# A mixture-of-experts loop: down weights as two 2 KB rows a partition, and transposes of contiguous blocks

## The chip, the cores and the metric

The kernel runs on one core of one Trainium2 chip. The metric is device time in microseconds (us) of one execution. Before the change it is 655.71 us, the median of 3 runs (650.53 to 657.73).

## What is computed

One transformer layer over 16 sequences of 128 tokens, width 512: an embedding lookup with trained corrections, attention with 32 heads of 16, and a mixture of 64 experts of which each token takes 8. The part that matters here, cut from the reference:

```python
logits = x @ gate_weight.T
topk_w, topk_idx = top_k(softmax(logits), 8)
topk_w = topk_w / sum(topk_w)
g = ragged_dot(sorted_tokens, w_gate, group_sizes)
u = ragged_dot(sorted_tokens, w_up, group_sizes)
out = ragged_dot(silu(g) * u, w_down, group_sizes)
y = sum(outs * topk_w[:, :, None], axis=1)
```

`w_gate` and `w_up` are 64 matrices of 512 x 192 and `w_down` 64 of 192 x 512, all float32. An expert's result is the sum over its 192 activated columns, so any order of these columns is right as long as `w_down`'s rows come in the same order.

## The kernel before

The kernel finds the distinct tokens, packs them into tiles of 128, and runs embedding, attention and routing once for each packed tile. Meanwhile it writes, for every expert, a list of its tokens. After that comes the loop that the change touches, lines 1276 to 1311 on TensorE. A tile is up to 128 tokens of one expert; the loop takes four tiles a turn (`Fori` over `quads`).

TensorE's work for tile g, in program order: it waits for `hid_ready` and transposes the activated rows of tile g (line 1301, two transposes of 128 x 96); gate and up of tile g + 1 (line 1285, four accumulating matmuls of 384 columns, in the profile eight instructions); the transposes of the gathered rows of tile g + 2 (line 1272, four, after waiting for the gather); then down of tile g (line 1308, two accumulating matmuls of 96 rows and 512 columns each, in the profile four instructions). ScalarE applies silu and copies the gathered transposes out of PSUM. VectorE multiplies silu, up and the token's weight into `hid` (line 1025), copies the transposed `hid` out of PSUM (line 1037), copies the index columns (lines 1019 and 1044) and the result (line 1046). GpSimd issues in each tile one gather of token rows for the tile four places on (line 542), and one scatter that adds the result rows to a sum in HBM (line 524).

SyncE feeds the weights: eight slots in SBUF, `load_expert` (lines 387 to 390) issues three loads of 384 KB for gate, up and down, all counted on the slot's one semaphore. For each expert SyncE first waits until the expert two places on has landed and tells TensorE of it through `expert_in` (`landed`, lines 404 to 406), then waits for `y_psum` of the last tile that uses the slot, and then issues the three loads for the expert eight places on. With these inputs an expert has one tile.

The 192 activated columns are split over the two accumulating steps of down. In SBUF a partition p of `wdn` (96 partitions) holds one run of 4 KB: rows 2p and 2p + 1 of the expert's matrix, which lie next to each other in HBM. So step c of down takes the activated columns c, c + 2, c + 4, ..., and the transposes read `hid` with a step of two elements.

Of the kernel before, what the change touches and what calls it, by code (L numbers as in the profile page):

```python
# [5 lines left out]
P = 128  # L6
# [40 lines left out]
def dedup_moe_lm_tower(nc, x, tok_w, tok_delta, tok_idx, w_q, w_k, w_v, w_o, gate_w, w_gate, w_up, w_down, out):  # L47
    B, S = x.shape
    VOCAB, D = tok_w.shape
    NTRAIN = tok_idx.shape[0]  # L50
    KVD = w_k.shape[0]
    E, _, I = w_gate.shape
    TOPK = 8
    DH = 16
# [4 lines left out]
    IC, IP = 2, I // 2  # L59
# [14 lines left out]
    with ExitStack() as ctx:  # L74
        def sb(name, shape, dt=F32):
            return ctx.enter_context(nc.sbuf_tensor(name, shape, dt))

        def sem(name):
            return ctx.enter_context(nc.semaphore(name))

        bank = [ctx.enter_context(nc.psum_tensor(f"bank{i}", [P, 512], F32)) for i in range(8)]


        ident = sb("ident", [P, P])
# [108 lines left out]
        is_e = sb("is_e", [P, TOPK, E])  # L193
# [36 lines left out]
        wdn = room[0:IP, SLOTS * 2 * C * I:SLOTS * (2 * C * I + IC * D)].rearrange("p (s n) -> p s n", s=SLOTS)  # L230
# [9 lines left out]
        y = [wkv_nat[:, 0, :], wkv_nat[:, 1, :], y_more[:, 0, :], y_more[:, 1, :]]  # L240
        final = [wq_nat[:, u, :] for u in range(4)]
        silu = attn[:, :, :].rearrange("p h d -> p (h d)")[:, 0:I]
        hid = [is_e[:, 4 * u:4 * u + 3, :].rearrange("p k e -> p (k e)").rearrange("p (a c) -> p a c", c=IC) for u in range(2)]
        hidT = [picked[0:IP, 4 * u:4 * u + 4, :].rearrange("p k e -> p (k e)").rearrange("p (c t) -> p c t", c=IC)
                for u in range(2)]

# [92 lines left out]
        slot_in = [sem(f"slot_in{s}") for s in range(SLOTS)]  # L339
# [13 lines left out]
        list_flat = list_dram  # L353
        gate_v = w_gate.rearrange("e (p c) i -> e p (c i)", c=C)
        up_v = w_up.rearrange("e (p c) i -> e p (c i)", c=C)
        down_v = w_down.rearrange("e (p c) n -> e p (c n)", c=IC)

        SCORE_BANKS = (0, 2, 1)
        BY_DVE = (0, 4)
# [9 lines left out]
        def _(sp):  # L369
# [17 lines left out]
            def load_expert(e, s):  # L387
                sp.dma_start(wgu[:, s, 0, :], gate_v[e]).then_inc(slot_in[s], 16)
                sp.dma_start(wgu[:, s, 1, :], up_v[e]).then_inc(slot_in[s], 16)
                sp.dma_start(wdn[:, s, :], down_v[e]).then_inc(slot_in[s], 16)  # L390

            for rows in (xn_dram, y_even):
                sp.dma_start(rows.rearrange("(c p) d -> p c d", p=P), zeros[:, :].unsqueeze(1).broadcast_to([P, B, D])
# [1 line left out]
            for s in range(SLOTS):  # L395
                load_expert(s, s)
# [20 lines left out]
            with sp.Fori(0, E // SLOTS - 1) as r:  # L417
                for s in range(SLOTS):
                    landed(r + 1 + (s + 2) // SLOTS, (s + 2) % SLOTS)
                    done = sp.value_load(tab_upto[0:1, bass.ds(r * SLOTS + s, 1)], min_val=1, max_val=TILES)  # L420
                    sp.wait_ge(y_psum, done)
                    load_expert((r + 1) * SLOTS + s, s)
# [637 lines left out]
        def _(pe):  # L1060
            mm, tr = nc.tensor.matmul, nc.tensor.transpose
# [4 lines left out]
            for i in range(4):  # L1066
                for b in range(4 * i, 4 * i + 4):
                    last = tr(bank[i][:, b % 4 * S:(b % 4 + 1) * S], ids_col[:, b:b + 1].broadcast_to([P, P]), ident[:, :])
# [9 lines left out]
            for src, ready, need, dst in ((same, same_ready, 4, bank[4]), (same_before, before_ready, 1, bank[5])):  # L1078
                pe.wait_ge(ready, need)
                for b in range(B):  # L1080
                    last = mm(dst[:, b:b + 1], src[:, b * S:(b + 1) * S], ones_b[:, 0:1], start=True, stop=True)
# [95 lines left out]
            with pe.Fori(0, ntiles) as n:  # L1177
# [24 lines left out]
                for g in range(G):  # L1202
# [13 lines left out]
                    for i in range(4):  # L1216
                        hd = i * R + r
                        last = mm(bank[6 + f][:, hd * 17:hd * 17 + 17], probsT[:, g % 2, i, :], v_aug[:, f * 4 + i, :],  # L1218
                                  start=True, stop=True)
# [8 lines left out]
                for half in range(2):  # L1228
                    for c in range(C):
                        last = mm(bank[5 - half][:, 0:D // 2], xnT[:, c, :], woT[:, c, half * D // 2:(half + 1) * D // 2],  # L1230
                                  start=(c == 0), stop=(c == C - 1))
# [8 lines left out]
                for c in range(C):  # L1240
                    last = mm(bank[5][:, 0:E], xnT[:, c, :], gwT[:, c, :], start=(c == 0), stop=(c == C - 1))
# [14 lines left out]
            for i in range(4):  # L1256
                if i >= 2:
                    pe.wait_ge(onehot_ready, i - 1)
                for b in range(4 * i, 4 * i + 4):
                    last = mm(bank[6 + i % 2][:, b % 4 * S:(b % 4 + 1) * S], pick[:, b, :], same[:, b * S:(b + 1) * S],  # L1260
                              start=True, stop=True)
# [7 lines left out]
            def transpose_gathered(g, u, turn):  # L1269
                pe.wait_ge(xg_in[u], turn * 16)  # L1270
                for c in range(C):
                    last = tr(bank[u % 2][:, c * P:(c + 1) * P], xg[u][:, :, c], ident[:, :])  # L1272
                last.then_inc(xgT_psum, 1)

            def slot_of_tile(g):
                return pe.value_load(tab_slot[0:1, bass.ds(g, 1)], min_val=0, max_val=SLOTS - 1)

            def expert_of_tile(g):
                return pe.value_load(tab_exp[0:1, bass.ds(g, 1)], min_val=1, max_val=E)

            def gate_up(g, u, slot, need):
                pe.wait_ge(expert_in, need)
                pe.wait_ge(xgT_ready, g + 1)
                for c in range(C):
                    last = mm(bank[2 + u][:, 0:2 * I], xgT[u][:, c, :],  # L1285
                              wgu[:, bass.ds(slot, 1), :, c * I:(c + 1) * I].rearrange("p o w i -> p (o w) i"),
                              start=(c == 0), stop=(c == C - 1))
                last.then_inc(gu_psum, 1)
# [4 lines left out]
            with pe.Fori(0, quads) as m:  # L1293
                for u in range(4):
                    g = m * 4 + u

                    slot = slot_of_tile(g) if u == 0 else slot_next
                    slot_next, expert_next = slot_of_tile(g + 1), expert_of_tile(g + 1)
                    pe.wait_ge(hid_ready, g + 1)
                    for c in range(IC):  # L1300
                        last = tr(bank[4 + u % 2][0:IP, c * P:(c + 1) * P], hid[u % 2][:, :, c], ident[:, :])  # L1301
                    last.then_inc(hidT_psum, 1)
                    gate_up(g + 1, 1 - u % 2, slot_next, expert_next)
                    transpose_gathered(g + 2, (u + 2) % 4, m + (1 if u < 2 else 2))
                    pe.wait_ge(hidT_ready, g + 1)
                    pe.wait_ge(y_ready, g + 1)
                    for c in range(IC):
                        last = mm(bank[6 + u % 2][:, :], hidT[u % 2][:, c, :],  # L1308
                                  wdn[:, bass.ds(slot, 1), c * D:(c + 1) * D].rearrange("p o n -> p (o n)"),
                                  start=(c == 0), stop=(c == IC - 1))  # L1310
                    last.then_inc(y_psum, 1)
# [42 lines left out]
```

## Time and profile before

| | |
|---|---|
| median of 3 runs | 655.71 us |
| profiled execution, its own time | 649.13 us |
| its span, first to last instruction | 647.4 us |
| PE busy | 572.6 us (88% of the span) |
| DVE, POOL, ACT busy | 290.4, 254.4, 165.1 us |
| DMA packets and bytes | 60955, 123.37 MB |
| weights' queue (q1) | 42256 packets, 100.59 MB, 49.2% of 16 engines over the span |

The profile is one execution taken by the hardware profiler. PE is TensorE, PEld its weight loads (which overlap its matmuls), DVE VectorE, ACT ScalarE, POOL GpSimd, SPq the instructions that SyncE's queue issues. L1301 is line 1301 of the kernel. A busy PE is not PE at its peak, as the ends of matmuls are modelled. "out<-in" names the tile or tensor written and those read; `room` holds the weights, `is_e` holds `hid`, `picked` its transpose, `wo_nat` and `wq_nat` the gathered rows. The share of a DMA queue is the time that its packets took, of 16 engines' time.

### The profile page before, as it was taken

How to read it: one execution, taken by the hardware profiler on the slowest of the kernel's cores; microseconds unless marked ns; L12 is line 12 of the kernel's file. 1: busy time of each engine (PE TensorE's matmuls, PEld its weight loads, DVE VectorE, ACT ScalarE, POOL GpSimd, SP SyncE). 2: the span in 40 equal slices, each digit the busy share in tenths (PEclk: the TensorE clock that was granted, in tenths of full speed). 3: DMA queues.
4: the chain of work that ended last, by engine and by line, in shares of the span. 5: the costliest groups of instructions: out<-in, count | busy, mean ns of one | idle time of the engine just before them, and what ended most of it. 6: DMA issues, size and time to landing. Idle time of an engine off the chain costs nothing.

```text
span 647.4 us, 10731 instructions
## 1 busy us (share of the span) xinstructions
PE 572.6 (88%) x2399; PEld 346.6 (54%) x2400; DVE 290.4 (45%) x878; ACT 165.1 (26%) x430; POOL 254.4 (39%) x232
## 2 busy tenths in 40 slices
PE   6889899999999805989999999999999999899677
PEld 6547586675757602545555455555555555455322
DVE  6877675867767572222333323332323333233222
ACT  2354452626345210111111111111111111111102
POOL 3102406052240664244444444445445544444400
PEclk9999998979799856999999999999999999999979
DMA  7699960001010003389989999999999999873356
GB/s 250 245 363 304 271 264 32 17 0 49 0 39 10 31 2 97 102 260 264 261 263 260 262 260 274 279 274 270 272 269 268 263 265 256 259 200 70 67 189 239
DMA packets 60955, 123.37 MB, mean 191 GB/s; under 512 B 14575, under 2 KB 18943, under 8 KB 60944
## 3 DMA queue, kind: packets, MB, share of 16 engines
q1 hardware_dynamic: 42256, 100.59, 49.2%
q0 software_dynamic: 17248, 20.03, 14.6%
q10 hardware_dynamic: 1440, 2.62, 1.1%
q8 instruction: 5, 0.08, 0.1%
q14 instruction: 6, 0.05, 0.0%
HBM read 102.08 MB, written 38.39 MB: 217 GB/s over the span
## 4 chain that ended last, share of the span: by engine, by line
PE 42%; DMA 21%; issue 17%; DVE 10%; POOL 3%; DVEq 3%; ACT 1%; SPq 1%; POOLq 0%; ACTq 0%
PE bank L1285 14%; DMA wo_nat<-xn_rows,gidx 13%; PE bank L1308 9%; DMA wq_nat<-xn_rows,gidx 4%; PE bank L1272 3%; PE bank L1130 3%; PE bank L1324 3%; DVEq L1016 2%; POOL expert_lists L499 2%; DVE ids_row_i L808 2%; DMA expert_lists<-list_rec,dest 2%; PE bank L1230 2%; PE bank L1301 2%; PE bank L1075 1%; DVE wkv_nat L1046 1%
## 5 line engine op out<-in xcount | busy, mean ns | idle before, releaser
L1285 PE MATMUL bank<-room,wo_nat 128*128 x520 | 179.0, 488 | 2.5 <-SPq L406 1.6
L1285 PEld LDWEIGHTS bank<-room,wo_nat 128*128 128x128 f32 x520 | 93.8, 190 | 54.4 <-issue 2.9
L1308 PE MATMUL bank<-room,picked 96*128 x256 | 120.5, 593 | 0.0
L1025 DVE SCALAR_TENSOR_TENSOR is_e<-bank,lists,attn 128x192 f32<-128x192 f32 x65 | 27.2, 418 | 158.6 <-ACT attn L667 158.6
L667 ACT ACTIVATE attn<-bank 128x192 f32<-128x192 f32 x65 | 21.5, 330 | 266.8 <-PE bank L1285 266.8
L542 POOL DMA_INDIRECT wo_nat<-xn_rows,gidx x34 | 35.5, 1044 | 90.1 <-DVE wkv_nat L1046 68.5
L499 POOL DMA_INDIRECT expert_lists<-list_rec,dest x48 | 57.6, 1199 | 33.9 <-DVE my_slot L859 21.7
L542 POOL DMA_INDIRECT wq_nat<-xn_rows,gidx x34 | 35.5, 1044 | 74.6 <-DVE ids_row_i L1046 49.0
L1308 PEld LDWEIGHTS bank<-room,picked 96*128 96x128 f32 x256 | 44.3, 193 | 30.7 <-issue 30.7
L661 ACT COPY wo_nat<-bank 128x512 f32<-128x512 f32 x66 | 38.6, 585 | 52.0 <-PE bank L1272 47.8
L629 ACT ACTIVATE wq_nat<-bank,negmax 128x128 f32<-128x128 f32 x160 | 45.1, 372 | 16.9 <-DVE negmax L903 16.9
L1019 DVE COPY gidx<-lists 128x1 int32 x68 | 10.5, 154 | 80.1 <-issue 80.1
L1180 PE MATMUL bank<-ids_row_i,qT 128*128 128x512 f32 x80 | 42.4, 624 | 0.6 <-DVE ids_row_i L808 0.3
L1301 PEld LDWEIGHTS bank<-ident,is_e 128*96 128x96 f32 x128 | 20.1, 170 | 41.0 <-issue 40.2
L1218 PEld LDWEIGHTS bank<-v_aug,wq_nat 128*128 128x128 f32 x320 | 41.4, 203 | 0.0
L1218 PE MATMUL bank<-v_aug,wq_nat 128*128 128x17 f32 x320 | 41.4, 263 | 0.0
L494 POOL TENSOR_TENSOR rstd<-var_eps,minus_half 128x1 f32<-128x1 f32 x11 | 6.2, 567 | 71.3 <-DVE var_eps L791 71.3
L1075 PE MATMUL bank<-wqT 128*128 128x512 f32 x34 | 20.9, 762 | 14.7 <-DMA y_odd_rows<-ids_row_i,sidx 9.0
L901 DVE TENSOR_REDUCE negmax<-bank 128x4 f32<-128x512 f32 x40 | 27.5, 688 | 13.5 <-PE bank L1180 10.0
L524 POOL DMA_INDIRECT y_even_rows<-wkv_nat,sidx x18 | 28.6, 1592 | 8.9 <-issue 7.1
L1272 PEld LDWEIGHTS bank<-ident,wo_nat 128*128 128x128 f32 x136 | 20.4, 206 | 21.6 <-DMA wo_nat<-xn_rows,gidx 16.5
L524 POOL DMA_INDIRECT y_odd_rows<-wkv_nat,sidx x18 | 28.6, 1589 | 6.7 <-issue 6.7
(249 smaller groups left out, 754.1 us busy)
## 6 DMA issues: line engine op xcount, KB each, us to landing
room<-in_L_ffn_w_gate_dram SPq DMA_DIRECT2D x64, 384.0 KB, 4.5
room<-in_L_ffn_w_up_dram SPq DMA_DIRECT2D x64, 384.0 KB, 9.8
room<-in_L_ffn_w_down_dram SPq DMA_DIRECT2D x64, 384.0 KB, 18.4
xn_rows<-zeros SPq DMA_DIRECT2D x1, 4096.0 KB, 13.1
y_even_rows<-zeros SPq DMA_DIRECT2D x1, 4096.0 KB, 24.3
y_odd_rows<-zeros SPq DMA_DIRECT2D x1, 4096.0 KB, 29.3
out_dram<-wq_nat SPq DMA_DIRECT2D x16, 256.0 KB, 2.0
room<-y_even_rows SPq DMA_DIRECT2D x3, 512.0 KB, 5.8
```

The lines of the kernel that those rows point to most:

```text
L499: nc.gpsimd.indirect_dma_start(list_flat, bass.IndirectOffsetOnAxis(ap=dest[:, k:k + 1], axis=0), list_rec[:, k, :], None, bounds_check=NC ...
L524: nc.gpsimd.indirect_dma_start(y_sums[u % 2], bass.IndirectOffsetOnAxis(ap=sidx[u][:, 0:1], axis=0), rows, None, bounds_check=ROWS - 1, oo ...
L542: nc.gpsimd.indirect_dma_start(xg[u].rearrange("p a c -> p (a c)"), None, xn_dram, bass.IndirectOffsetOnAxis(ap=gidx[u][:, 0:1], axis=0), ...
L629: last = nc.scalar.activation(probs[:, g % 2, i, :], bank[SCORE_BANKS[g % 3]][:, i * P:(i + 1) * P], ACT.Exp, bias=negmax[:, g, i:i + 1])
L661: nc.scalar.copy(xgT[u].rearrange("p c t -> p (c t)"), bank[u][:, :]).then_inc(xgT_ready, 1)
L901: step(red(negmax[:, g, :], bank[SCORE_BANKS[g % 3]][:, :].rearrange("p (i k) -> p i k", i=4), X, ALU.max))
L1180: mm(bank[SCORE_BANKS[g % 3]][:, :], qT[:, f, r, :], kT[:, f, :, :].rearrange("p i t -> p (i t)"), start=True, stop=True).then_inc(scores_ ...
L1218: last = mm(bank[6 + f][:, hd * 17:hd * 17 + 17], probsT[:, g % 2, i, :], v_aug[:, f * 4 + i, :], start=True, stop=True)
L1272: last = tr(bank[u % 2][:, c * P:(c + 1) * P], xg[u][:, :, c], ident[:, :])
L1285: last = mm(bank[2 + u][:, 0:2 * I], xgT[u][:, c, :], wgu[:, bass.ds(slot, 1), :, c * I:(c + 1) * I].rearrange("p o w i -> p (o w) i"), st ...
L1301: last = tr(bank[4 + u % 2][0:IP, c * P:(c + 1) * P], hid[u % 2][:, :, c], ident[:, :])
L1308: last = mm(bank[6 + u % 2][:, :], hidT[u % 2][:, c, :], wdn[:, bass.ds(slot, 1), c * D:(c + 1) * D].rearrange("p o n -> p (o n)"), start= ...
```

## The change

Step c of down now takes the contiguous columns 96c to 96c + 95. The load of `w_down` puts rows p and 96 + p of the matrix into partition p: two pieces of 2 KB that lie 96 rows (192 KB) apart in HBM, side by side in SBUF. `hid` is still written in one contiguous run by line 1025, and is read by the transposes in two contiguous blocks of 96. The instructions of all engines and their order stay as they were; the one shape that changes is that of the load of `w_down`, from 96x1024 to 96x2x512.

```diff
-        hid = [is_e[:, 4 * u:4 * u + 3, :].rearrange("p k e -> p (k e)").rearrange("p (a c) -> p a c", c=IC) for u in range(2)]
+        hid = [is_e[:, 4 * u:4 * u + 3, :].rearrange("p k e -> p (k e)").rearrange("p (c a) -> p c a", c=IC) for u in range(2)]
...
-        down_v = w_down.rearrange("e (p c) n -> e p (c n)", c=IC)
+        down_v = w_down.rearrange("e (c p) n -> e p c n", c=IC)
...
-                sp.dma_start(wdn[:, s, :], down_v[e]).then_inc(slot_in[s], 16)
+                sp.dma_start(wdn[:, s, :].rearrange("p (c n) -> p c n", c=IC), down_v[e]).then_inc(slot_in[s], 16)
...
-                        last = tr(bank[4 + u % 2][0:IP, c * P:(c + 1) * P], hid[u % 2][:, :, c], ident[:, :])
+                        last = tr(bank[4 + u % 2][0:IP, c * P:(c + 1) * P], hid[u % 2][:, c, :], ident[:, :])
```

## Rows read from the trace of the kernel before

**Rows 1.** Windows: stretch, length, busy PE, PEld, DVE, ACT, POOL; clock, DMA, GB/s

```profile
262.00:607.00 345.00, 327.49 (x1151) 186.10 (x1150) 106.91 (x317) 58.59 (x129) 165.40 (x126) 1.00 0.86 242
300.00:540.00 240.00, 229.87 (x804) 129.81 (x803) 75.74 (x224) 40.87 (x89) 117.06 (x89) 1.00 0.93 266
```

**Rows 2.** Weight loads of three transposing lines: ns min/median/max, first and last start

```profile
L1301 PEld LDWEIGHTS bank<-ident,is_e x128: 164/167/191, 262.8 to 603.8; 128*96 128x96 f32 x128
...
L1186 PEld LDWEIGHTS bank<-ident,wq_nat x160: 138/141/226, 41.9 to 206.5; 128*128 128x128 f32 x160
...
L1272 PEld LDWEIGHTS bank<-ident,wq_nat x128: 195/208/219, 265.4 to 596.8; 128*128 128x128 f32 x128
```

**Rows 3.** Timeline of PE, an undisturbed tile: start us, us, line, operands

```profile
578.36 0.38 PE L1301 MATMUL bank<-ident,is_e 128*96 128x128 f32 x2
...
581.16 0.63 PE L1272 MATMUL bank<-ident,wo_nat 128*128 128x128 f32 x4
...
583.35 0.38 PE L1301 MATMUL bank<-ident,is_e 128*96 128x128 f32 x2
```

**Rows 4.** Timeline of PE, two waits: in brackets idle us before, and releaser

```profile
450.31 0.75 PE L1272 MATMUL bank<-ident,wo_nat 128*128 128x128 f32 x4 [0.88 <-DMA wo_nat<-xn_rows,gidx]
...
556.69 2.84 PE L1285 MATMUL bank<-room,wo_nat 128*128 x8 [1.60 <-SPq L406]
```

**Rows 5.** DMA, 300 to 540 us: queue, packets, MB, share; issues, median us to landing

```profile
q1 hardware_dynamic: 17327, 51.12, 68.6%
q0 software_dynamic: 10017, 12.76, 24.5%
...
room<-in_L_ffn_w_down_dram SPq DMA_DIRECT2D x44, 384.0 KB, 18.1
wq_nat<-xn_rows,gidx POOLq DMA_INDIRECT x23, 7.0
```

**Rows 6.** DMA, 582 to 590 us, when few weights move

```profile
q1 hardware_dynamic: 108, 0.32, 10.4%
...
wq_nat<-xn_rows,gidx POOLq DMA_INDIRECT x2, 3.2
```

**Rows 7.** DMA, 270 to 300 us, early in the loop

```profile
room<-in_L_ffn_w_down_dram SPq DMA_DIRECT2D x5, 384.0 KB, 7.9
wo_nat<-xn_rows,gidx POOLq DMA_INDIRECT x4, 6.8
```

**Rows 8.** DMA, 520 to 540 us, late in the loop

```profile
room<-in_L_ffn_w_down_dram SPq DMA_DIRECT2D x4, 384.0 KB, 23.8
```

**Rows 9.** Timeline of SyncE, three issues of w_down: start us, us that the issue took

```profile
501.66 0.38 SPq L390 DMA_DIRECT2D room<-in_L_ffn_w_down_dram  x1
...
507.31 1.25 SPq L390 DMA_DIRECT2D room<-in_L_ffn_w_down_dram  x1
...
551.76 4.64 SPq L390 DMA_DIRECT2D room<-in_L_ffn_w_down_dram  x1
```

**Rows 10.** Timeline of PE, four contiguous transposes in an attention tile

```profile
198.62 0.60 PE L1186 MATMUL bank<-ident,wq_nat 128*128 128x128 f32 x4
```

**Rows 11.** DMA, 84 to 91 us, the zeroing of a buffer in 2 KB rows

```profile
q1 hardware_dynamic: 1213, 2.47, 90.5%
```

**Rows 12.** DMA, 10 to 16 us, lists written in 512 B rows

```profile
DMA packets 2547, 1.78 MB, mean 296 GB/s; under 512 B 48, under 2 KB 2224, under 8 KB 2547
...
q1 hardware_dynamic: 2547, 1.78, 96.5%
```

**Rows 13.** DMA, 620 to 626 us, reads of 2 KB rows from HBM

```profile
q1 hardware_dynamic: 771, 1.48, 69.0%
```

**Rows 14.** Waits, 262 to 607 us: total us, times, longest us

```profile
PE bank L1272 <- DMA wo_nat<-xn_rows,gidx: 7.7, 10, 1.4
...
PE bank L1272 <- DMA wq_nat<-xn_rows,gidx: 2.9, 4, 1.4
```

## The prediction

> **What bounds the kernel now.** I read the busy time by stretches first, since the change touches only the expert loop. From 262 to 607 us TensorE is busy 327.49 of 345 us, so it idles 17.5 us there, 10.1 of them between 300 and 540 [rows 1]. Its granted clock is 1.00 throughout [rows 1], the 2.4 GHz level. The loop runs 64 tiles: 128 transposes of activated rows, two a tile [rows 2]. The timeline of TensorE shows an undisturbed tile: the activated rows' transposes start at 578.36, gate and up follow, the transposes of gathered rows at 581.16, down, and the next tile's first transposes at 583.35, 4.99 us later [rows 3]. 64 of these are 319 us: more than nine tenths of the loop cannot be touched by a transfer. A tile takes 345 / 64 = 5.4 us on average.
>
> The 17.5 us of idle time are mostly waits for gathered rows. A typical one: the transposes at 450.31 came 0.88 us late, put down to the gather [rows 4]. A gather takes 7.0 us to land while weights stream [rows 5], and 3.2 us when few weights are moving [rows 6].
>
> Then the DMA side, by queue. Weights take 68.6% and gathers with scatters 24.5% of the 16 engines between 300 and 540 [rows 5]: 93% on average, so some engine is full. The three loads of an expert count on one semaphore, so the time of the last (w_down) is that of the slowest engine. It is 7.9 us early in the loop [rows 7], 18.1 over the middle [rows 5] and 23.8 late [rows 8]: that engine falls behind by 15.9 us over 245 us, 0.35 us a tile. The load is issued when its slot's tile is done and needed seven tiles (some 37 us) later, so a landing of 24 us does no harm by itself. But SyncE's issue of w_down, 0.38 us at 501.66, takes 1.25 at 507.31 and 4.64 at 551.76 [rows 9]: the queue takes no more. SyncE also tells TensorE which experts have landed, so it then speaks late: the gate and up of 556.69 waited 1.60 us for line 406 [rows 4].
>
> **The change, part by part.**
>
> *Transposes (lines 243 and 1301).* Same count, shapes and order; only the stationary operand's step falls from two elements to one. The weight load takes 167 ns now (96 columns, step 2); with 128 columns it is 141 at step 1 and 208 at step 4 [rows 2]. So the new one lies between 106 (141 scaled by 96/128) and 141: 26 to 61 ns less, 128 times. All of that lies under the matmuls before it, save where TensorE stood idle just before, chiefly at the loop's 16 back edges: 16 x 26 to 61 ns is 0.4 to 1.0 us. The transposing matmuls: four take 0.60 us at step 1 [rows 10] and 0.63 at step 4 [rows 3], 10 ns each; two at step 2 take 0.38 [rows 3], so at most 5 ns is left in one, 128 x 5 = 0.6 us. Together between 0 and -1.6 us; I take -0.5, since the step-2 row stands nearest to the step-1 one.
> By the Trainium skill ("TensorE: Matmul & The Clock Gate", section "LDWEIGHTS (loading the stationary operand)") a weight load costs its columns over 1.2 GHz, whatever they come from: an estimate of 80 ns before and after, and this term would be 0. The rows differ from it: 128 columns took 141 and 208 ns, and the step is what tells them apart.
>
> *Down weights (lines 356 and 390).* The same 384 KB an expert, but 192 pieces of 2 KB in place of 96 of 4 KB. Taking them as spread evenly, an engine has 12 pieces for 6. Price of a piece: between 84 and 91 us the zeroing moves 2 KB pieces, 1213 in 90.5% of 16 x 7 us, 83.6 ns each [rows 11]. Between 10 and 16 us 2176 of the 2547 packets are 512 B, 323 are larger and 48 only count a semaphore [rows 12]; 96.5% of 96 us less 323 x 84 and 48 x 10 ns leaves 30 ns for 512 B. So a piece costs 12 ns and then 36 ns a KB, and a pair of 2 KB pieces 12 ns more than one of 4 KB: 6 x 12 = 72 ns an expert on each engine, on about 5 us of work a tile (0.93 of 5.4).
> Bounds: in MB, the weights cost 41.6 us a MB of engine time where little else runs (10.4% of 16 x 8 us for 0.32 MB [rows 6]), the 2 KB zeroing 40.9 [rows 11]: no cost, even a gain of 2% (-20 ns an expert). Reads of 2 KB rows at the end cost 44.8 (69.0% of 96 us for 1.48 MB [rows 13]), 8% more: 24.6 KB an engine x 3.2 us is 79 ns, and under the loop's load (51.5 us a MB, 68.6% of 3840 us for 51.12 MB [rows 5]) about 100 ns. I take 72 ns.
> What hides it: 70 ns a tile comes on top of the slowest engine's 0.35 us, so w_down lands some 3 us later at the end, 27 for 24, against the 37 allowed. The eight loads ahead of the loop cost 8 x 72 ns = 0.6 us of DMA time, beside the attention tiles and long before their weights are used.
> What may not hide is SyncE's queue. If it is full by pieces, an expert now brings 28 pieces and 3 semaphore writes to an engine, 31 for 25. Issues began to stall with 23.8 us, 4.4 tiles of 5.4, in flight: 110 pieces, which is 3.5 experts or 19 us after. The landing passes 19 us near 430 instead of 507 us, 14 loads earlier. Hold-ups grow by 0.42 us a load and reach the 5 us that SyncE has per tile some 10 loads later, near 485; from there to the last load, 14 tiles go at the slow engine's pace: 14 x 0.42 = 5.9 us, less the 1.6 that is lost today. In such tiles the gather waits (10.1 us over 44 tiles, 0.23 each) are swallowed: -3.2. Net +1.1 us, and +4.3 if nothing is swallowed. If the queue counts loads and not pieces: 0. I take +1.1.
>
> *Gathers.* They share engines with pieces that are now shorter. Lower bound -8 us (rival 2), upper bound 0; I take 0, as a gather landed in 6.8 us early and 7.0 later [rows 5, 7] while the backlog more than doubled.
>
> Sum: 649.13 (span 647.4 and 1.7 around it) - 0.5 + 1.1 + 0 = 649.7 us for the profiled execution. That execution is 6.6 us below the median of the runs shown, 655.71; with the same difference of 0.6 I forecast 656.3.
>
> **Rivals.**
>
> 1. *Slower: SyncE's full queue sets TensorE's pace.* At 100 ns an expert the landing grows by 0.45 us a tile; with fewer experts fitting, hold-ups start near 400 and reach a tile's slack near 455. Then 21 loads at 0.45 us are 9.5 us, not swallowed: 655.7 + 9.5 - 1.6 + 0.4 = 664. It decides from the load at which the issue of w_down passes about 5 us. For it: the 4.64 us issue and the wait of 1.60 [rows 9, 4]. Against it: between 507 and 551 us TensorE never waited for SyncE.
>
> 2. *Faster: gathers get their turn sooner.* If an engine alternates queues packet by packet, a gather waits for weight pieces of 2.6 KB on average and not 3.35 (73.7 KB in 28 or 22 pieces), 22% less. Of the 7.0 us, 3.8 are due to load [rows 5, 6]; if that were all turns, 0.8 us would come off, and of the waits (14 on the matmuls, 10.6 us together [rows 14]) only 14 x 0.8 = 11 us at most could go, so nearly all of them; I take three quarters, -8, so 648. For it: the gather's time hardly grows with the backlog of weights, as turns would have it. Against it: the slow engine has no less work to do, and with faster tiles it lags more.
> The Trainium skill ("DMA: Bandwidth & Descriptors", "Queues, rings and completion order") says that an engine goes round its queues a packet at a time; the steady 7 us beside a growing backlog agrees, but no row shows how a packet is cut on this queue.
>
> 3. *The pieces are joined again on their way*, and only the transposes change: 655.
>
> **How the numbers follow.** Forecast (656.3, from 651 to 661) 0.63; rival 1 0.20; rival 2 0.13; rival 3 0.04, which counts as no change. A measurement of this kernel can tell about 1% (6.6 us) from no change. Rival 2 lies beyond that on the fast side, rival 1 on the slow: faster 0.13, same 0.67, slower 0.20. The range, 647 to 667, takes in both rivals and leaves the tails beyond them.
>
> **What would show it.** Right: the weight load of line 1301 between 106 and 141 ns; a tile without waits still 4.99 us; 6144 more packets in all, 96 an expert; w_down landing near 27 us late in the loop; first long issue of w_down near 430 us; gathers still 7 us; TensorE idle 16 to 20 us in the loop. Rival 1 would show waits for line 406 in ten tiles or more. Rival 2 would show gathers under 6.8 us and less than 12 us of idle time. I am wrong altogether if 2 KB reads cost clearly more than 100 ns an expert, which the share of the weights' queue between 300 and 540 us would tell: above 74%.

## The result and the profile after

The changed kernel takes 655.71 us (median of 20 executions, 652.60 to 670.55), the kernel before 653.54 us on the same chip (median of 20, 642.62 to 662.99). The ratio is 1.0105 [1.0067, 1.0142]; a few executions with a disturbance of their own are in the medians and not in the ratio. On two other chips it was 1.0048 [1.0003, 1.0092] and 1.0147 [1.0083, 1.0211]. So the change makes the kernel slower by about 1%, some 7 us on the first chip.

The profiled execution took 660.1 us, with a span of 658.3, against 649.13 and 647.4 before: 10.9 us more in span. Of these, 10.0 lie in the expert loop: from the first to the last load of line 1301 it was 341.0 us (262.8 to 603.8 [rows 2]) and is 351.0 now. As the ratio is 1.01, this pair of profiles shows the effect rather large. The changed kernel was profiled once on each of the other two chips, with a loop of 342.5 and 343.5 us, so one profile by itself tells where the time goes and not how much it is.

The stretches that answer to [rows 1], with the same columns, the first lengthened to the later end of the loop:

```profile
262.00:618.00 356.00, 330.26 (x1155) 184.49 (x1154) 106.52 (x317) 59.09 (x130) 165.75 (x126) 1.00 0.86 235
300.00:540.00 240.00, 224.02 (x778) 124.19 (x778) 72.30 (x215) 40.04 (x87) 113.55 (x87) 1.00 0.94 259
```

TensorE idles 356.00 - 330.26 = 25.7 us of the loop, where it was 17.5. Between 300 and 540 us it issued 778 matmuls instead of 804 [rows 1]; its granted clock is 1.00 as before, the 2.4 GHz level. The waits of TensorE from 262 to 618 us (total us, times, longest us) name the new idle time; [rows 14] are those of before:

```profile
PE bank L1285 <- SPq L406: 10.4, 11, 1.9
PE bank L1272 <- DMA wo_nat<-xn_rows,gidx: 7.5, 10, 1.3
...
PE bank L1272 <- DMA wq_nat<-xn_rows,gidx: 1.9, 4, 0.7
```

Line 406, where SyncE says that an expert's weights have landed, was waited for once (1.60 us [rows 4]) and is now waited for 11 times, from 409.50 to 583.47 us. The gather waits went from 10.6 [rows 14] to 9.4 us. The sum of these, +8.8 - 1.2 = +7.6, makes up most of the 8.2 us of new idle time. (A stretch from first to last load of line 1301 has the same 8.2 us more idle time and 1.8 us more busy time.)

The weights on their way, in the stretches of [rows 7], [rows 5] and [rows 8] in turn (queue rows: packets, MB, share; issue rows: count, KB each, median us to landing):

```profile
room<-in_L_ffn_w_down_dram SPq DMA_DIRECT2D x6, 384.0 KB, 10.6
...
q1 hardware_dynamic: 20951, 49.84, 70.2%
q0 software_dynamic: 9697, 12.35, 23.8%
room<-in_L_ffn_w_down_dram SPq DMA_DIRECT2D x43, 384.0 KB, 20.3
wq_nat<-xn_rows,gidx POOLq DMA_INDIRECT x22, 7.1
...
room<-in_L_ffn_w_down_dram SPq DMA_DIRECT2D x4, 384.0 KB, 21.0
```

A MB of weights costs 70.2% of 3840 us over 49.84 MB = 54.1 us of engine time; it was 51.5. The landing is longer early (10.6 us at 270 to 300 for 7.9; 9.0 and 8.4 in the other two profiles of the changed kernel) and ends at 20 to 21 us instead of 23.8 [rows 8]. The issues of w_down, as in [rows 9] (start us, us that the issue took):

```profile
361.57 0.36 SPq L390 DMA_DIRECT2D room<-in_L_ffn_w_down_dram  x1
...
366.54 0.61 SPq L390 DMA_DIRECT2D room<-in_L_ffn_w_down_dram  x1
...
371.53 1.69 SPq L390 DMA_DIRECT2D room<-in_L_ffn_w_down_dram  x1
```

The hold-ups of w_down start at 371 us instead of 507. What one does to TensorE is seen in the timeline of all engines from 414 to 427 us (in brackets idle us before, and releaser):

```profile
414.94 0.37 SPq L388 DMA_DIRECT2D room<-in_L_ffn_w_gate_dram  x1
415.41 3.73 SPq L389 DMA_DIRECT2D room<-in_L_ffn_w_up_dram  x1
419.23 2.07 SPq L390 DMA_DIRECT2D room<-in_L_ffn_w_down_dram  x1
419.35 0.38 PE L1301 MATMUL bank<-ident,is_e 128*96 128x128 f32 x2
...
421.59 2.84 PE L1285 MATMUL bank<-room,wo_nat 128*128 x8 [1.86 <-SPq L406]
...
423.15 3.52 SPq L390 DMA_DIRECT2D room<-in_L_ffn_w_down_dram  x1
```

SyncE starts three loads at 414.94 and is held in the second and third until 421.30. Only then can it say that the next expert has landed. TensorE, which could have begun that expert's gate and up right behind the transposes of 419.35, begins at 421.59.

The transposes did what the diff says. The weight load, and two starts in an undisturbed tile:

```profile
L1301 PEld LDWEIGHTS bank<-ident,is_e x128: 123/127/129, 263.5 to 614.5; 128*96 128x96 f32 x128
```

```profile
604.51 0.38 PE L1301 MATMUL bank<-ident,is_e 128*96 128x128 f32 x2
...
609.50 0.38 PE L1301 MATMUL bank<-ident,is_e 128*96 128x128 f32 x2
```

The load takes 127 ns instead of 167 [rows 2]; the tile is 4.99 us as before [rows 3]. In such a tile all 40 ns lie under other work.

### The profile page after: what moved, and what is told of

Read it like the earlier page. It is cut to its first block, busy times and chain, and to the rows that moved or that the text cites. A ratio compares the mean times of both kernels' runs of the same rounds, so it can differ in the third digit from the quotient of the medians.

```text
span 658.3 us, 10731 instructions
## 1 busy us (share of the span) xinstructions
PE 574.0 (87%) x2399; PEld 344.4 (52%) x2400; DVE 289.9 (44%) x878; ACT 165.4 (25%) x430; POOL 253.7 (39%) x232
## 3 DMA queue, kind: packets, MB, share of 16 engines
q1 hardware_dynamic: 48400, 100.59, 50.4%
## 4 chain that ended last, share of the span: by engine, by line
PE 37%; issue 20%; DMA 15%; SPq 12%; DVE 9%; POOL 5%; DVEq 2%; ACT 1%; POOLq 0%; ACTq 0%
PE bank L1285 14%; PE bank L1308 8%; DMA wo_nat<-xn_rows,gidx 8%; SPq L388 4%; SPq L390 4%; SPq L389 3%; POOL expert_lists L499 3%; PE bank L1272 3%; PE bank L1324 3%; DMA wq_nat<-xn_rows,gidx 2%; DMA expert_lists<-list_rec,dest 2%; PE bank L1075 1%; DVE ids_row_i L808 1%; DVEq L1016 1%; PE bank L1130 1%
## 5 line engine op out<-in xcount | busy, mean ns | idle before, releaser
L1285 PE MATMUL bank<-room,wo_nat 128*128 x520 | 180.6, 490 | 11.4 <-SPq L406 10.4
L499 POOL DMA_INDIRECT expert_lists<-list_rec,dest x48 | 56.7, 1181 | 32.8 <-DVE my_slot L859 20.6
L629 ACT ACTIVATE wq_nat<-bank,negmax 128x128 f32<-128x128 f32 x160 | 45.2, 372 | 17.5 <-DVE negmax L903 17.5
L1180 PE MATMUL bank<-ids_row_i,qT 128*128 128x512 f32 x80 | 43.9, 647 | 0.5 <-DVE ids_row_i L808 0.3
L1301 PEld LDWEIGHTS bank<-ident,is_e 128*96 128x96 f32 x128 | 15.2, 126 | 43.1 <-issue 42.4
```

The source lines that it names most:

```text
L499: nc.gpsimd.indirect_dma_start(list_flat, bass.IndirectOffsetOnAxis(ap=dest[:, k:k + 1], axis=0), list_rec[:, k, :], None, bounds_check=NC ...
L629: last = nc.scalar.activation(probs[:, g % 2, i, :], bank[SCORE_BANKS[g % 3]][:, i * P:(i + 1) * P], ACT.Exp, bias=negmax[:, g, i:i + 1])
L1180: mm(bank[SCORE_BANKS[g % 3]][:, :], qT[:, f, r, :], kT[:, f, :, :].rearrange("p i t -> p (i t)"), start=True, stop=True).then_inc(scores_ ...
L1285: last = mm(bank[2 + u][:, 0:2 * I], xgT[u][:, c, :], wgu[:, bass.ds(slot, 1), :, c * I:(c + 1) * I].rearrange("p o w i -> p (o w) i"), st ...
```

## The experiments

The account so far: shorter pieces cost engine time and fill SyncE's queue earlier, SyncE is held, TensorE is told late. Rivals: the transposes; the 192 KB between the two rows of a partition; that only the late telling costs time, and not the engines' pace. Twelve kernels ran in three groups, each group on one chip beside the kernel before (medians 657.37, 654.81 and 654.36 us).

**1. Transposes alone.** The kernel before with the change's lines 243 and 1301 only.

```diff
-... .rearrange("p (a c) -> p a c", c=IC) for u in range(2)]
+... .rearrange("p (c a) -> p c a", c=IC) for u in range(2)]
-... hid[u % 2][:, :, c], ident[:, :])
+... hid[u % 2][:, c, :], ident[:, :])
```

> The kernel before with the transposes of contiguous blocks alone; w_down keeps its 4 KB rows, so the columns that down sums are paired with other rows of w_down than in the reference. If the transposes matter not at all, as all theories of the slowdown say: ratio to before 0.997 to 1.003, weight load of line 1301 at 127 ns as in the changed kernel, first long issue of w_down late in the loop (after 480 us), at most two waits for line 406. If the transposes are what made it slower: ratio 1.007 to 1.014.

Measured: 653.80 us, ratio 0.9989 [0.9933, 1.0044]. The weight load, and the waits of TensorE from 262 us to the loop's end:

```profile
L1301 PEld LDWEIGHTS bank<-ident,is_e x128: 122/126/204, 262.6 to 606.0; 128*96 128x96 f32 x128
```

```profile
PE bank L1285 <- SPq L406: 3.9, 4, 2.3
```

The transposes cost and bring nothing that shows in the time. Four waits for line 406 are two more than I allowed: with 4 KB pieces their number already moves from one execution to the next (1 in the profile before, 4 here), so one profile's count by itself settles little. One profile's loop settles as little: it is 343.4 us here, with long pieces, as long as in two of the three profiles of the changed kernel. The landing (17.5 us for 18.1 [rows 5]) and the first hold-up (477 us, 0.95 us long, where I expected it after 480) are those of the long pieces.

**2. Pieces of 2 KB that lie side by side in HBM.** The kernel before, transposes as they were; each 4 KB row is cut in two, and the halves go to two places of SBUF (the load of line 390 and down's matmuls of line 1308 address them there).

```diff
-        wdn = room[...].rearrange("p (s n) -> p s n", s=SLOTS)
+        wdn = room[...].rearrange("p (c s n) -> p s c n", c=IC, s=SLOTS)
-        down_v = w_down.rearrange("e (p c) n -> e p (c n)", c=IC)
+        down_v = w_down.rearrange("e (p c) n -> e p c n", c=IC)
```

> The kernel before, transposes as before, with each 4 KB row of w_down written as two pieces of 2 KB to places apart in SBUF; in HBM the two pieces lie side by side. Theory 1 (number of pieces: each costs the full engines extra time, and 31 descriptors an expert fill SyncE's queue sooner): as the changed kernel, ratio 1.007 to 1.014, landing of w_down above 19 us from about 360 us on, long issues of w_down from about 370 us, 8 to 14 waits for line 406. Theory 2 (distance: reading two rows 192 KB apart in HBM is what is slow): ratio 0.997 to 1.004, landing and issues as before.

Measured: 656.57 us, 1.0009 [0.9955, 1.0064]. From 300 to 540 us, and the waits:

```profile
q1 hardware_dynamic: 21064, 50.10, 70.2%
...
room<-in_L_ffn_w_down_dram SPq DMA_DIRECT2D x43, 384.0 KB, 20.1
```

```profile
PE bank L1285 <- SPq L406: 7.8, 11, 1.5
```

The trace is that of the changed kernel: the same share and landing, 11 waits, hold-ups from 359 us. The time is not: the ratio lies in the range that I had set for the distance (0.997 to 1.004), and its interval ends below the 1.007 of the pieces. I ran it again beside the changed kernel itself, on a third chip:

> The 2 KB pieces that lie side by side in HBM, once more, beside the changed kernel on one chip. Theory 1 (number of pieces): ratio to before within 0.006 of that of the changed kernel beside it, 8 to 14 waits for line 406. Theory 2 (distance in HBM): 0.006 or more below it.

> The changed kernel on the chip of these runs, to stand beside them: ratio 1.003 to 1.015, 6 to 14 waits for line 406.

Measured: 655.60 us, 1.0042 [0.9975, 1.0109], with 6.4 us in 9 waits; the changed kernel beside it 660.75 us, 1.0147 [1.0083, 1.0211], with 8.8 us in 10. The two ratios differ by 0.0105, more than the 0.006 that I had set as agreement, though their intervals overlap. So cutting the rows brings the mechanism by itself, with no distance between them. By time, though, both runs fell on the side that I had set for the distance, and neither is clear of the kernel before. Engine time a MB does not part the two either: 53.8 and 52.3 us with the halves side by side, 54.1, 52.4 and 52.4 in the three profiles of the changed kernel. How much of the 1% is the pieces' and how much the distance's stays open.

**3. Telling one expert further ahead.** SyncE says three places ahead, and not two, which experts have landed, so that a hold-up finds TensorE already told. In the changed kernel, and in the one before:

```diff
-            for s in range(2):
+            for s in range(3):
...
-                    landed(r + 1 + (s + 2) // SLOTS, (s + 2) % SLOTS)
+                    landed(r + 1 + (s + 3) // SLOTS, (s + 3) % SLOTS)
```

> The changed kernel, but SyncE tells TensorE of a landed expert one place earlier (three places on in place of two), so that an issue that is held up does not hold up the telling. Theory A (the experts have landed, only SyncE speaks late): the 11 waits for line 406 go, TensorE's idle time in the loop falls by 8 us or more, ratio to before 0.995 to 1.003. Theory B (the weights themselves come late because the DMA engines are full, SyncE's lateness is only how it shows): the waits stay or move to gathers, ratio 1.006 to 1.014.

> The kernel before with the same earlier telling. It had one wait for line 406, of 1.6 us. Theory A: that wait goes, ratio 0.996 to 1.000. Theory B: no change, 0.998 to 1.002. Both: gather waits stay (10 us of matmul waits in the loop), so no run of before can gain more than about 2 us by it.

Measured: the changed kernel 654.62 us (median of 6, from 642.88 to 659.77, without a ratio; 657.37 for the kernel before beside it). These times decide nothing. Its waits are shorter in all, but as many:

```profile
PE bank L1285 <- SPq L406: 7.1, 11, 1.0
```

The kernel before with the same edit: 650.90 us, 0.9934 [0.9881, 0.9987], and no wait for line 406. So one expert more of notice does not take the 11 waits away. The landings counted on the slots' semaphores show why. At every wait for line 406 in the three profiles of the changed kernel the expert had landed 9 to 12 us before SyncE, held as in the timeline above, said so; with the earlier telling it had still landed 4 to 8 us before. So at these waits it was the word that came late, and not the weights. The gate and up of an expert began a median of 10.9 us after its landing (tiles 30 to 58 of the changed kernel first profiled), and 5.1 us with the earlier telling: TensorE draws one tile nearer to the landings, once, and then waits for SyncE as before. What then sets the pace, by this account, is how fast the fullest engine empties the queue, and the profiled pair agrees: experts landed 5.81 us apart (27 to 55) while TensorE took 5.78 us a tile, for 5.74 and 5.45 in the kernel before. In the other two profiles of the changed kernel TensorE came near to that pace (5.56 and 5.50, 5.70 and 5.57).

That the kernel before gained 0.66% (4.3 us) from the edit is more than its one wait of 1.60 us explains. Four waits of 3.9 us, as in experiment 1 with long pieces on the same chip, would explain it; no profile of the kernel before itself was taken there, so this stays open.

**4. Pieces of 1 KB.** If pieces are what matters, halving them again has to make it worse.

```diff
-        wdn = room[...].rearrange("p (s n) -> p s n", s=SLOTS)
+        wdn = room[...].rearrange("p (q s n) -> p s q n", q=2 * IC, s=SLOTS)
-        down_v = w_down.rearrange("e (p c) n -> e p (c n)", c=IC)
+        down_v = w_down.rearrange("e (p c) (h n) -> e p (c h) n", c=IC, h=2)
```

> The kernel before, transposes as before, with each 4 KB row of w_down written as four pieces of 1 KB apart in SBUF, side by side in HBM: 43 descriptors an expert and engine, after 25 in before and 31 in the changed kernel. Theory 1 (SyncE's queue is full by descriptors, some 105 on the fullest engine): the first long issue of w_down comes when w_down lands in about 15 us (105 / 43 = 2.4 experts of 6.2 us), where before it came at 24 and in the changed kernel at 20 to 21, that is near 330 us; expert waits (line 406) 20 or more; the loop from the first to the last transposes of line 1301 takes 358 to 375 us (341.0 before, 351.0 changed). Theory 2 (it is full by loads, or by bytes): the first long issue comes at a landing of 24 us or more, as before.

Measured: 674.83 us, 1.0351 [1.0277, 1.0424]. From 300 to 540 us, and the waits:

```profile
q1 hardware_dynamic: 28442, 48.83, 71.1%
...
room<-in_L_ffn_w_down_dram SPq DMA_DIRECT2D x42, 384.0 KB, 16.8
```

```profile
PE bank L1285 <- SPq L406: 15.4, 18, 1.9
```

A MB costs 55.9 us. The landing is capped lower (16.8 us), the first hold-up comes at 338 us, and TensorE waits more often, though 18 waits and a loop of 354.4 us are a little less than I expected. This is the clearest sign that the queue is full by descriptors: the same bytes and the same three loads an expert, in more pieces, and fewer of them fit.

That can be counted. An expert brings an engine 25, 31 or 43 descriptors with pieces of 4, 2 or 1 KB (16 for gate and up, 6, 12 or 24 for down, three semaphore writes). An example from the changed kernel: when the issue of 423.15 ended, at 426.67, SyncE had issued before it 36 experts and a gate and an up, 36 x 31 + 18 = 1134 descriptors to an engine; of the slowest engine's, 33 experts had landed at 422.12 and the next landed at 427.34, so some 33.9 x 31 = 1050 were done: 84 were under way. Over every issue that took more than 0.9 us the median is 86 in the kernel before (19 issues, 3.44 experts), 88 in the changed one (68 issues, 2.82 experts), 88 with the halves side by side and 93 with 1 KB (2.16 experts). The other two profiles of the changed kernel have 88 each. The number of experts that fit falls by more than a third; the number of descriptors hardly moves.

**5. Engines relieved.** In both kernels the scatters' row numbers are taken from the pad, so that valid rows are no longer added to by the engines that carry them. The experts' part is missing from the output.

```diff
-  nc.vector.tensor_copy(sidx[u][:, :], lists[:, bass.ds(this_c, 1), 0]).then_inc(sidx_set, 1)
+  nc.vector.tensor_copy(sidx[u][:, :], pad_list[:, 0:1, 0]).then_inc(sidx_set, 1)
```

> The kernel before with the scatter's rows all sent to the pad: it is still issued, but adds no expert's result to the sum, so the output lacks the experts' part. Theory 1 (the lag of w_down is that of the engines that also carry gathers and scatters of valid rows): with about a quarter of these engines' work gone, w_down lands in 6 to 11 us through the whole loop and no issue is long. Rival (the lag comes from the reads of weights alone): landing grows to 20 us as before.

> The changed kernel with the scatter's rows all sent to the pad, the experts' part missing as in the run beside it. Theory 1: on engines that are not full the pieces of 2 KB cost nothing: landing 6 to 12 us through the loop, no waits for line 406, loop within 2 us of that of the kernel before with the same left out. Rival (2 KB pieces are slow in themselves): loop 8 us or more longer than that one's.

Measured: 628.19 us, 0.9656 [0.9605, 0.9708], with the long pieces, and 627.14, 0.9665 [0.9598, 0.9733], with the short ones. From 300 to 540 us, first the kernel before so edited (columns as in [rows 1] and [rows 5]):

```profile
300.00:540.00 240.00, 238.98 (x858) 140.20 (x857) 75.73 (x237) 43.13 (x95) 125.82 (x96) 1.00 0.84 262
...
room<-in_L_ffn_w_down_dram SPq DMA_DIRECT2D x48, 384.0 KB, 5.7
```

then the changed one:

```profile
300.00:540.00 240.00, 238.89 (x859) 138.51 (x858) 75.98 (x239) 43.03 (x94) 125.58 (x96) 1.00 0.85 262
...
room<-in_L_ffn_w_down_dram SPq DMA_DIRECT2D x48, 384.0 KB, 5.3
```

With the scatters' load gone, the landing does not grow, no issue in the loop is held, and pieces of 2 KB cost no time: TensorE is busy 239 of 240 us in both. They still cost engine time, 49.7 us a MB for 49.1. So the change is paid for only where an engine falls behind.

The changed kernel ran once more beside these:

> The changed kernel once more, on the chip of these runs, to stand beside them. All theories: ratio 1.005 to 1.015, 8 to 14 waits for line 406, first long issue of w_down near 370 us at a landing of 20 to 21 us.

Measured: 655.60 us, 1.0048 [1.0003, 1.0092], with 4.6 us in 6 waits for line 406, fewer than expected, and the first hold-up of w_down at 398 us and not near 370. On the third chip (experiment 2) it came at 418. The size and the onset of the effect move between chips and executions; the kind of wait does not. The weights' queue from 300 to 540 us, the first hold-up of w_down and the waits, here:

```profile
q1 hardware_dynamic: 21406, 50.96, 69.5%
...
397.61 1.06 SPq L390 DMA_DIRECT2D room<-in_L_ffn_w_down_dram  x1
...
PE bank L1285 <- SPq L406: 4.6, 6, 1.2
```

and on the third chip:

```profile
q1 hardware_dynamic: 21299, 50.68, 69.2%
...
418.10 1.03 SPq L390 DMA_DIRECT2D room<-in_L_ffn_w_down_dram  x1
...
PE bank L1285 <- SPq L406: 8.8, 10, 1.5
```

**6. Valid rows spread over all partitions.** A list's valid rows come first, so they lie in its first partitions, and the engines of these carry most of the gathers and scatters. Here the lists are loaded in blocks of 16 rows, each to every eighth partition (the engines that wait for a list's semaphore then wait for 128 instead of 16).

```diff
-  sp.dma_start(lists[:, 0:4 * E, :]...[p c (e t)], list_rows[:, 0:4, :]).then_inc(lists_in, 16)
-  sp.dma_start(lists[:, 4 * E:, :]...[p c (e t)], list_rows[:, 4:, :]).then_inc(other_lists_in, 16)
+  for some, landed_in in ((slice(0, 4), lists_in), (slice(4, NCH), other_lists_in)):
+      for block, j in enumerate((0, 1, 4, 5, 2, 3, 6, 7)):
+          sp.dma_start(lists[j::8, some.start * E:some.stop * E, :]...[p c (e t)],
+                       list_rows[16 * block:16 * block + 16, some, :]).then_inc(landed_in, 16)
```

> The kernel before, but the lists are loaded so that a tile's valid tokens, which lie in the first partitions of a tile, are spread over all partitions (blocks of 16 list rows go to every eighth partition; 8 list loads in place of one, some 3 to 4 us more ahead of the loop). Theory 1 (w_down lags because the same few engines carry the gathers and scatters of all valid rows): landing stays under 12 us through the loop, no long issue of w_down, gather waits shrink, ratio 0.975 to 0.99. Rival (the DMA engines are full on the whole, 93%): landing grows past 18 us as before, ratio 1.000 to 1.010.

> The changed kernel with the same spreading of the valid tokens. Theory 1: as the run beside it, ratio within 0.005 of that one's, no wait for line 406: with no engine full the 2 KB pieces cost nothing. Rival: 1.005 to 1.02, with 8 or more waits for line 406 as in the changed kernel.

Measured: 647.51 us, 0.9937 [0.9878, 0.9997], with long pieces, 648.63, 0.9936 [0.9872, 1.0001], with short ones. From 300 to 540 us, the kernel before with spread rows:

```profile
300.00:540.00 240.00, 230.81 (x818) 132.94 (x818) 76.19 (x229) 41.19 (x90) 119.79 (x91) 1.00 0.99 277
...
room<-in_L_ffn_w_down_dram SPq DMA_DIRECT2D x46, 384.0 KB, 6.3
```

and the changed one:

```profile
300.00:540.00 240.00, 228.72 (x801) 127.44 (x800) 74.49 (x221) 41.29 (x90) 117.86 (x89) 1.00 1.00 273
...
room<-in_L_ffn_w_down_dram SPq DMA_DIRECT2D x44, 384.0 KB, 8.0
```

The engines' mean share rises to 0.99 and 1.00, the landing falls to 6 to 8 us, the waits for line 406 are gone, and the piece size no longer shows in the ratios. In engine time it does (50.9 and 53.3 us a MB), and the one profile of each has a loop of 331.5 us with long pieces and 337.4 with short ones, more apart than the medians, so a small cost is not ruled out. Both medians lie below the kernel before, by less than I expected (0.975 to 0.99): the loop with long pieces starts 4.7 us later, as the lists now come in 16 loads instead of 2, and with all engines full gathers still keep TensorE waiting. The Trainium skill ("DMA: Bandwidth & Descriptors", "The descriptor swizzle") ties an engine to groups of four neighbouring partitions in a transfer to 128 of them; that a new placement of rows alone takes the landing from 18.1 [rows 5] to 6.3 us agrees with it, though the traces do not name the engine of a packet.

## Why the prediction was right, and where it missed

The time came out inside the range (647 to 667) and 0.6 us from the predicted 656.3. That is closer than the reasoning deserves, as the kernel before measured 653.54 here and not 655.71. The forecast itself was no change within 1%, and the ratio is 1.0105, with 1% inside its interval: the truth, some 7 us, lies between the forecast (+0.6 us) and rival 1 (+8.3), nearer to the latter, and by rival 1's mechanism, SyncE's full queue. That the forecast time was met is luck.

- **Transposes, -0.5 us.** The weight load, 127 ns, is inside the predicted 106 to 141; experiment 1 shows no time from it.
- **6144 more packets.** Exactly so: 42256 to 48400 in the weights' queue. Rival 3, pieces joined again, is out.
- **The price of a piece: 72 ns an expert on an engine, at most 100.** In the first pair of profiles it was (54.1 - 51.5) us a MB x 1.18 MB / 16 = 0.19 us, beyond the bound. In the other two profiles of the changed kernel, at 52.4 us a MB, it was 0.06 to 0.07 us, as the sum had it. With the halves side by side it was 0.17 and 0.06, with the earlier telling 0.22. So the term came out near its 72 ns in some executions and at two to three times that in others. By the durations of single packets in the first pair, two pieces of 2 KB take 2 x 114 ns for 212 in one of 4 KB, which is 6 x 16 = 96 ns an expert, and the 3 KB pieces of gate and up, which did not change, went from 155 to 161 ns, another 16 x 6 = 96 ns; in the other two they are at 156 to 157, and a pair of 2 KB pieces takes 2 x 110. Why packets were slower in some executions is open.
- **When the queue is full: the step that failed.** The mechanism was right, its size was not, in all three profiles: the queue holds 86 to 88 descriptors and not 110 (I had counted the load being issued as already in the queue), so 2.8 experts and not 3.5 fit. Hold-ups came at 371, 398 and 418 us and not 430, and the first wait for line 406 at 409.50, 418.13 and 470.88 and not 485. TensorE then waited 10.4, 4.6 and 8.8 us for SyncE, where the sum had 5.9. (Growing by 0.42 us a load, hold-ups reach 5 us after 12 loads and not after the sum's 10; that moves the sum by less than 1 us.)
- **What hides it.** The forecast let gather waits swallow 3.2 us; in this pair of profiles they fell by 1.2, but the other two of the changed kernel show 6.9 and 5.1 us for 10.6 [rows 14], that is 3.7 and 5.5 less, so this term is not settled either way. In the first pair tiles 27 to 59 took 5.77 us each for 5.45 before: 32 x 0.32 = 10 us, the whole difference of the two loops, while tiles 8 to 27 took 101.8 us for 101.7. Eleven and ten waits for line 406 are the sign that rival 1 named, ten tiles or more; the six of the remaining profile are not. The three ratios stand for 3 to 10 us, with rival 1's 8.3 among them.
- **The landing of 27 us.** It stayed at 21.0, 19.6 and 20.6 in the three profiles. A full queue caps the backlog: I had extended a line beyond the point where my own mechanism ends it. My sign for a dear piece, above 74% in the weights' queue, was ill chosen for a like reason: at 0.19 us the share rose only to 70.2%, since fewer bytes moved. Engine time a MB shows it.
- **Gathers, 0.** 7.1 us for 7.0 [rows 5], and 7.3 with pieces of 1 KB. (Those into `wo_nat` went from 7.5 to 7.0, but 7.0 they are with long pieces in experiments 1 and 3 as well.) Rival 2 is out. The Trainium skill ("DMA: Bandwidth & Descriptors", "Queues, rings and completion order") says that an engine goes round its queues a packet at a time. If a packet were a piece, or a fixed number of pieces, a turn would have become shorter with them; the runs show no gather landing sooner at any of the three sizes.

Open: how much of the time is the 192 KB distance's and how much the pieces' own; why telling earlier brought the kernel before more than its one wait; why the shorter pieces cost 0.06 us an expert in some executions and 0.2 in others; and 1.8 us of more TensorE busy time in the changed loop first profiled, of which matmuls shown longer after a wait (2.84 for 2.75 us, ten times more) are about one.

## What to carry to other kernels

Where a queue's issuing engine also carries signals, count the descriptors under way to the fullest engine against what the queue holds, and not only bytes: cutting rows in two cost no time here as long as no engine fell behind, and brought the hold-ups forward where one did. Price a descriptor under the load in which it will run, and judge it by engine time a MB, not by the queue's share. If one engine lags while the mean share is below one, look at which partitions carry the work: spreading the rows took away the waits that the piece size had brought. And take the size of an effect from many executions: three profiles of one kernel priced the shorter pieces at 0.06 to 0.19 us an expert.

## What the runs showed of the hardware that I had not expected

- SyncE's queue takes 86 to 93 descriptors to the fullest engine, with pieces of 4, 2 or 1 KB alike; the issue of a load then takes 1 to 6 us instead of 0.4, and everything behind it on SyncE waits.
- In one profile of three, packets whose size did not change (3 KB) took 161 ns for 155 when their neighbours on the engine were cut in two; in the other two they took 156 to 157.
- The contiguous transposing load of 96 columns took 127 ns, more than 96/128 of the 141 ns that 128 columns take [rows 2]: it does not scale with the columns alone.
